# Eight cores, a chain of attentions and feed-forward layers: one branch per engine for all phases, and the second attention's first products inside the first's end

## Chip, cores and metric

The kernel runs on the 8 cores of one Trainium2 chip. The metric is the device time in microseconds (us) of the slowest core. Cores 2b and 2b+1 compute batch b: the even core the tiles 0 to 4 of the sequence, the odd core tiles 5 to 7 and what those need of earlier tiles. A tile is 128 tokens. No core sends data to another. Engines: TensorE (PE, its weight loads PEld), VectorE (DVE), ScalarE (ACT), GpSimd (POOL), and SyncE (SP), which issues transfers.

## What is computed

The input x has 4 batches of 1024 tokens with 128 channels. Cut to what matters:

```
xn = layernorm(x)
x  = x + attn0(xn) + ffn0(xn)      # attn0: 16 heads of 8, rope, full softmax; ffn0: fp6 blocks of 32
xn = layernorm(x)
x  = x + attn1(xn) + layers(xn)

attn1: q,k,v = silu(x Wq), silu(x Wk), silu(x Wv); beta = sigmoid(x Wb); q,k of norm 1
       o_t = (q_t . state) * sigmoid(x Wf - dt_bias);  state = A*state + beta_t k_t v_t^T   (16 heads of 64)
       out = (rmsnorm(o) * sigmoid(x Wg + bg)) Wo
layers, six times: x = local_attention(shift(x)) + x      # windows of 32, rotary, q and k of norm 1
                   x = (a * gelu(gate)) W2 + x            # a, gate = layernorm(shift(x)) W1 + b1
```

## The kernel before

There are four phases, each a function that writes a program for every engine: `l0_phase` (first attention and its feed-forward), `l1_attn_phase` (the second attention, a scan turned into products by tiles), `l1_ffn_phase` (the six layers) and `store_phase`. Each opens an `nc.Block()`, and at the end of a block all engines meet at a barrier. Inside a block each engine calls `by_plan` (L91): it waits for the transfer of one number, `part`, loads it (L96), and branches (L97) to the program of `PLANS[0]` (even cores) or, the far side, of `PLANS[1]` (odd cores). The odd cores' plan has `queries` 8, `first` 3, `states` the tiles 0 to 4, `outs` the tiles 5 to 7. So an engine branches up to four times, and always after the part of a phase that both plans share.

`l0_phase`. The shared part projects all 8 tiles to q, k, v and turns the keys (`keep_k` on ScalarE L449). VectorE ends it with L812, which waits for ScalarE's exponentials L455 and L456; those are already behind ScalarE's branch. Then, behind the branch, per query tile: scores (TensorE L610), their maxima (VectorE L819), the scores again with the maximum taken off (L623), exponentials (ScalarE L513), values (TensorE L635). Each tile ends in a serial chain that runs during the next tile: `keep_o` (L492), `turn_o` (L643), `divide` (L837), `turn_out` (L648), `keep_out` (L497), `project` (L654, L655), `residual` (L845), `norm2` (ends in L750), `turn_xn2` (L659), `keep_xn2` (L502, writes XN, the second attention's input), and GpSimd's copy of XN to XA (L409, the layers' input). For the last tile (`last`) nothing runs beside this chain.

`l1_attn_phase`. VectorE clears the state (L1223). TensorE computes the beta products of all tiles (L1160), then keys and values of each state tile (`project`, L1081) into the PSUM banks PB and PA; ScalarE takes them (`keep_kv`: silu L994, square L1002), VectorE sums the squares and takes the inverse root (`sums` L1238, `norms` L1250), GpSimd scales the values (L961), and TensorE accumulates the state (L1119). ScalarE's tables for sigmoid and silu are loaded in turn (1.28 us each).

`l1_ffn_phase`. VectorE clears a part of kT (L1925) and multiplies rotary tables (L1938), TensorE projects (L1706), VectorE rotates (L1948, L1949), ScalarE squares (L1540), and so on, by an order written out by hand in `second_part`. SP loads the weights of layer 1 first.

`store_phase`. ScalarE copies each output tile of XA (L2174), TensorE turns it (L2184), VectorE adds X (L2193), SP stores it (L2202).

Of the kernel before, what the change touches and what calls it, by code (L numbers as in the profile page):

```python
# [24 lines left out]
P = 128  # L25
# [225 lines left out]
def l0_phase(nc, io, keep):  # L251
# [3 lines left out]
    with ExitStack() as ctx:  # L255
# [3 lines left out]

        wqkv = sb("wqkv0", [P, 3 * C])  # L260
        bqkv = sb("bqkv0", [P, 3 * C])
        wo = sb("wo0", [P, C])
# [13 lines left out]

# [3 lines left out]
        qkv = sb("qkv0", [P, 3 * C])  # L280
        t1, t2 = sb("ropea", [P, 2 * C]), sb("ropeb", [P, 2 * C])
        hi, mid = sb("hi", [P, 2 * C], BF16), sb("mid", [P, 2 * C], BF16)
        Ktok = sb("Ktok", [P, HEADS, SLOT], BF16)
        Qtok = sb("Qtok", [P, NT, HEADS, SLOT], BF16)

        kT = sb("kT0", [P, NCH, T], BF16)
        qTm = sb("qTm", [P, NCH, P], BF16)
        qTe = sb("qTe", [P, NCH, P], BF16)
# [4 lines left out]
        PT = sb("PT0", [P, RING, NT, P])  # L293
# [8 lines left out]

        pS = ps("pS", [P, BANKS, 512])
        pE = ps("pE", [P, BANKS, NT // 2, P])
# [3 lines left out]
        oh = pM[:].rearrange("p (h d) -> p h d", d=32)  # L308
        pP = pS[:, 0, 0:3 * C]
# [10 lines left out]
        s = {n: sem("l0_" + n) for n in names}  # L320
        block = ctx.enter_context(nc.Block())
# [8 lines left out]
        @block.sync  # L330
        def _(sp):
# [22 lines left out]
        @block.gpsimd  # L354
        def _(pool):
# [56 lines left out]
            by_plan(pool, keep, follow)  # L412

        @block.scalar
        def _(act):
# [110 lines left out]
            def follow(plan):  # L526
                last = plan.queries - 1
                tables()
                keep_q(1)
                keep_qe(0)  # L530
                for i in range(plan.queries):
                    tile(i, last)
                keep_xn2(last - 1)
                keep_o(last)
                keep_out(last)
                keep_xn2(last)

            by_plan(act, keep, follow)

        @block.tensor  # L540
        def _(pe):
# [158 lines left out]
            def follow(plan):  # L700
# [17 lines left out]
                for part in range(2):  # L718
                    values(last, QUADS - 1, part)
                turn_xn2(last - 1)  # L720
                pe.wait_ge(s["xn2_kept"], last)
                turn_o(last)
                turn_out(last)
                project(last)
                turn_xn2(last)
                pe.wait_ge(s["xn2_kept"], plan.queries)

            by_plan(pe, keep, follow)
# [23 lines left out]
        @block.vector  # L752
        def _(dve):
# [125 lines left out]
            def follow(plan):  # L879
# [10 lines left out]
                divide(last, ch)  # L890
                residual(last, ch)
                for step in range(4):
                    norm2(last, ch, step)
                dve.wait_ge(s["xn2_turned"], plan.queries)

            by_plan(dve, keep, follow)


def l1_attn_phase(nc, io, keep):
# [3 lines left out]
    with ExitStack() as ctx:  # L903
# [36 lines left out]
        s = {n: sem("l1_" + n) for n in names}  # L940
        block = ctx.enter_context(nc.Block())
# [6 lines left out]
        @block.gpsimd  # L948
        def _(pool):
            pool.wait_ge(w_in, ATTN1_IN)  # L950

            def follow(plan):
                none, outs, _ = counts(plan)
                for n in range(none):
# [27 lines left out]
            by_plan(pool, keep, follow)  # L982

        @block.scalar
        def _(act):
            act.wait_ge(w_in, ATTN1_IN)

            def follow(plan):
                none, outs, _ = counts(plan)
                def keep(n, dst, ready, kept, func, bank=PB):  # L990
# [13 lines left out]
                def keep_qkv(m):  # L1004
# [16 lines left out]
                    square(n, ks, "k_kept", sqb, "sqk")  # L1021
                    if n > 0:
# [11 lines left out]
                def keep_kv(n):  # L1034
# [3 lines left out]
                    keep(n, twoK[n % 2], "k_ready", "k_kept", ACT.Silu)  # L1038
                    if n > 1:
# [7 lines left out]
                act.activation(bt[:, 0:none + outs].rearrange("p n h -> p (n h)"), PD[:, 1, 0:(none + outs) * HEADS],  # L1047
# [3 lines left out]
                keep_qkv(0)  # L1051
                gates(0)
# [13 lines left out]
            by_plan(act, keep, follow)  # L1066

        @block.tensor
        def _(pe):
# [3 lines left out]
            def follow(plan):  # L1073
                none, outs, shift = counts(plan)
                def project(m, n, k, bias, done, free, parts=(0, 1), bank=PB):
# [86 lines left out]
                if none:  # L1162

                    pe.wait_ge(s["st_zeroed"], 2)
                    pe.matmul(PC[:, 0, :], zeros[:, 0:P], zeros[:], start=True, stop=False, skip_group_check=True)
                for n in range(none):
                    project(n, n, 1, None, "k_ready", ("k_kept", n - 1) if n else None)
                    if n > 1:
                        accumulate(n - 2)
                    project(n, n, 2, None, "v_ready", ("v_kept", n - 1) if n else None, bank=PA)  # L1170
# [1164 lines left out]
```

## Time and profile before

| | us |
|---|---|
| median of 3 runs (1066.66 to 1069.44) | 1067.38 |
| the profiled execution | 1068.64 |
| its span on the slowest core, core 3 | 1066.8 |
| spans of the odd cores | 1064.2 to 1066.8 |
| spans of the even cores | 1045.6 to 1047.8 |
| on core 3: L492, copy of the attention's outputs | 0.59 |
| L502, copy of one XN | 0.28 |
| L1223, clearing St and zeros | 0.91, 0.27 |

The page is of core 3. TensorE is busy 841.2 us (79%), VectorE 847.0 (79%), ScalarE 611.7 (57%), GpSimd 337.0 (32%). The boundaries of the phases on core 3: the first branch of the working engines at 61 us, the second attention from 311, the layers from 441, the store from 1061. Where a row says "issue" the engine stood idle and waited for nothing that the profile shows. A row's first number is its start, the second how long it or its merged group took.

### The profile page before, as it was taken

The numbers are of one execution on the slowest core, as the hardware profiler recorded it, in microseconds if no ns is written. First come the engines' busy times: TensorE is split into PE (matmuls) and PEld (weight loads), VectorE is DVE, ScalarE is ACT, GpSimd is POOL, SyncE is SP. The second block draws the span as 40 slices with busy tenths as digits, with TensorE's granted clock in tenths as the row PEclk, the third lists the DMA queues.
The fourth block names the chain that finished last, engine by engine and source line by source line (L and its number), as shares of the span: only waits on it lengthen the run. The fifth ranks groups of instructions, "written<-read, shape, count | busy, mean of one in ns | idle before, by whom it ended". The sixth has DMA issues, their size and how long they took to land. (4 is left out here: it accounts for less than half of the span.)

```text
span 1066.8 us, 24922 instructions; the slowest of 8 cores (1045.6 to 1066.8 us)
## 1 busy us (share of the span) xinstructions
PE 841.2 (79%) x9825; PEld 567.3 (53%) x9825; DVE 847.0 (79%) x1791; ACT 611.7 (57%) x1123; POOL 337.0 (32%) x610
## 2 busy tenths in 40 slices
PE   1658888778859888456889898778889898989874
PEld 0314655555644566224656666545566566656663
DVE  6979888889436686665998999778899999989962
ACT  1655776777826652143566666556566676666651
POOL 7068810000002321255323332342333234323410
PEclk9999999999979998677999999989999999999995
DMA  5500000000000000211131153025212511522110
GB/s 165 150 2 1 3 2 2 2 3 2 3 3 1 1 2 1 92 51 40 44 77 42 40 141 76 5 52 142 66 41 82 132 47 41 145 64 51 41 41 8
DMA packets 35253, 50.74 MB, mean 48 GB/s; under 512 B 6960, under 2 KB 19502, under 8 KB 34350
## 3 DMA queue, kind: packets, MB, share of 16 engines
q1 hardware_dynamic: 28358, 38.46, 14.2%
q10 hardware_dynamic: 6760, 10.48, 3.1%
q8 instruction: 84, 1.38, 0.5%
q14 instruction: 51, 0.42, 0.1%
HBM read 21.45 MB, written 0.20 MB: 20 GB/s over the span
## 5 line engine op out<-in xcount | busy, mean ns | idle before, releaser
L1706 PE MATMUL PR<-Wqkv,XA 128*128 128x512 f32 x320 | 181.6, 652 | 39.1 <-ACT sqa L1540 15.2
L819 DVE TENSOR_REDUCE mxh<-pS 128x1 f32<-128x512 f32 x256 | 159.1, 684 | 20.1 <-PE pS L610 15.7
L513 ACT ACTIVATE PT<-pE 128x512 f32<-128x512 f32 x256 | 135.2, 608 | 35.5 <-PE pE L623 34.6
L1458 POOL TENSOR_TENSOR qc<-qc,t2q 128x512 f32<-128x512 f32 x52 | 65.1, 1273 | 232.7 <-DVE t2q L1949 226.7
L623 PE MATMUL pE<-qTe,kT 64*128 64x128 bf16 x1024 | 83.6, 223 | 7.7 <-ACT PT L513 7.1
L1706 PEld LDWEIGHTS PR<-Wqkv,XA 128*128 128x128 f32 x320 | 51.1, 200 | 63.3 <-issue 59.6
L1458 POOL TENSOR_TENSOR kc<-kc,t2k 128x512 f32<-128x512 f32 x54 | 69.1, 1299 | 45.8 <-DVE t2k L1949 45.7
L635 PE MATMUL pO<-PT,Vaug 128*9 128x128 f32 x2048 | 69.0, 278 | 0.0
L1570 ACT ACTIVATE kT<-PS 64x512 f32<-64x512 f32 x108 | 63.9, 592 | 8.8 <-PE PS L1722 5.9
L1777 PE MATMUL PO<-V,TP 128*32 128x128 f32 x1664 | 57.1, 278 | 14.8 <-POOL V L1492 10.8
L610 PE MATMUL pS<-kT,qTm 64*128 64x512 bf16 x128 | 48.2, 440 | 22.4 <-DVE mxh L819 16.8
L623 PEld LDWEIGHTS pE<-qTe,kT 64*128 64x128 bf16 x1024 | 56.8, 96 | 15.7 <-ACT PT L513 12.9
L1580 ACT ACTIVATE E<-E 128x512 f32<-128x512 f32 x52 | 32.6, 626 | 55.0 <-DVE E L2018 55.0
L610 PE MATMUL pS<-kT,Ktok 64*128 64x512 bf16 x128 | 44.8, 415 | 17.1 <-DVE mxh L819 17.0
L1788 PEld LDWEIGHTS PM<-oT,Wo 128*128 128x128 f32 x416 | 50.4, 192 | 13.2 <-issue 11.7
L409 POOL COPY XA<-XN 64x128 f32<-64x128 f32 x10 | 2.9, 286 | 172.0 <-ACT XN L502 171.7
L1803 PE MATMUL PF<-xnT,W 128*128 128x128 f32 (+1 forms) x312 | 51.9, 306 | 6.2 <-ACT G L1596 2.6
L1803 PEld LDWEIGHTS PF<-xnT,W 128*128 128x128 f32 (+1 forms) x312 | 39.7, 190 | 31.8 <-ACT G L1596 24.5
L1748 PE MATMUL PS<-kT,qT 128*32 128x128 f32 x1664 | 56.2, 276 | 0.0
L1777 PEld LDWEIGHTS PO<-V,TP 128*32 128x32 f32 x1664 | 43.0, 110 | 24.5 <-POOL V L1492 11.1
L635 PEld LDWEIGHTS pO<-PT,Vaug 128*9 128x9 f32 x2048 | 50.4, 92 | 7.8 <-issue 1.6
L1748 PEld LDWEIGHTS PS<-kT,qT 128*32 128x32 f32 x1664 | 42.2, 109 | 22.4 <-issue 22.4
(297 smaller groups left out, 2034.2 us busy)
## 6 DMA issues: line engine op xcount, KB each, us to landing
V<-V SPq DMA_DIRECT2D x156, 128.0 KB, 2.4
V<-V SPq DMA_DIRECT2D x104, 64.0 KB, 2.1
Wqkv<-in_L_ffn_Wqkv ACTq DMA_DIRECT2D x4, 1536.0 KB, 6.8
Wqkv<-in_L_ffn_Wqkv SPq DMA_DIRECT2D x2, 1536.0 KB, 9.0
Wo<-in_L_ffn_Wo ACTq DMA_DIRECT2D x4, 512.0 KB, 10.8
W<-in_L_ffn_W ACTq DMA_DIRECT2D x4, 341.0 KB
Wo<-in_L_ffn_Wo SPq DMA_DIRECT2D x2, 512.0 KB, 9.9
W<-in_L_ffn_W SPq DMA_DIRECT2D x2, 341.0 KB
```

Of the source, the lines that this page charges most:

```text
L513: act.activation(PT[:, (n * HEADS + h) % RING, 4 * part:4 * part + 4], pE[:, e % BANKS], ACT.Exp, scale=SCALE0).then_inc(s["exp_done"], 1)
L610: pe.matmul(pS[:, j % BANKS, :], twoQ[n % 2][r, h // 2, :], kT[r, h // 2, a * 512:a * 512 + 512], start=True, stop=True).then_inc(s["s_rea ...
L623: mm = pe.matmul(pE[:, e % BANKS, j % 4, :], kT[r, h // 2, j * P:j * P + P], qTe[r, h // 2, :], start=True, stop=True)
L635: mm = pe.matmul(pO[r:r + D0 + 1, q, :], Vaug[:, j, h, :], PT[:, (n * HEADS + h) % RING, j, :], start=(j == 0), stop=(j == NT - 1), skip_g ...
L819: dve.tensor_reduce(mxh[:, h, a:a + 1], pS[:, j % BANKS, :], AX_X, ALU.max).then_inc(s["max_done"], 1)
L1458: ins = pool.tensor_tensor(dst, dst, halves(t2[:])[:, :, e, :], ALU.add)
L1570: ins = act.activation(kT[r, a, 4 * h:4 * h + 4, WINDOW + P * u:WINDOW + P * u + P], chunks(PS[r, h, :]), ACT.Copy)
L1706: pe.matmul(PR[:, h, :], tile(XA, n), Wqkv[:, l % 2, c:c + 512], start=True, stop=True)\
L1748: mm = pe.matmul(PS[r:r + WINDOW, g, (c % 4) * P:(c % 4) * P + P], qT[:, c, r:r + WINDOW], kT[:, :, c, k:k + D1], start=False, stop=(c % 4 ...
L1777: mm = pe.matmul(PO[r:r + WINDOW, (c % 4) * P:(c % 4) * P + P], TP[:, c, r:r + WINDOW], V2[:, i[n] % 2, w, :, c, :], start=True, stop=True ...
L1788: mm = pe.matmul(yA, Wo[:, steps[n][0] % 2, c, :], oT[:, c, :], start=(c == 0), stop=(c == NCH - 1))
L1803: mm = pe.matmul(fwide[0:w, k, :], W1[:, steps[m][0] % 2, first + c:first + c + w], xnT[:], start=True, stop=True)
```

## The change

All phases share one block and no barrier stands between them. TensorE, ScalarE and VectorE branch as their first act, and their programs for a part hold all phases. GpSimd still does the shared part first and branches once behind it; SP issues the shared transfers first and branches once, ahead of the loads of layer 1. What the barriers kept apart, buffers of one phase laid over those of another, is now kept by waits on the earlier phase's semaphores (`l0[...]`, `l1[...]`), and buffers are laid out in another order.

The last query tile's chain leaves `l0_phase` and is interleaved with the second attention's first products. Their banks change for it: values go to PD in place of PA. The beta products are made for the first 7 tiles and, later, for the last. The store turns XA's halves in place, without ScalarE's copies.

```
     def program(plan):                      # TensorE; the others alike
         l0["pe"](pe, plan)
         l1["pe"](pe, plan)
         ffn["pe"](pe, plan)
         store["pe"](pe, plan)
     by_plan(pe, keep, program)
...
 # l1_pe
+                def turn_back():
+                    l0_pe["turn_o"](last)
+                    l0_pe["turn_out"](last)
+                def last_inputs():
+                    l0_pe["turn_xn2"](last)
+                    pe.wait_ge(l0["xn2_kept"], last + 1)
+                    pe.matmul(PA[:, 0, 0:HEADS], XN[:, last, :], wb[:], start=True, stop=True).then_inc(s["b_ready"], 1)
+                for part in range(2):
+                    l0_pe["values"](last, QUADS - 1, part)
+                l0_pe["turn_xn2"](last - 1)
+                pe.wait_ge(l0["xn2_kept"], last)
+                pe.wait_ge(l0["exp_done"], 2 * HEADS * plan.queries)
+                pe.wait_ge(l0["max_done"], 2 * HEADS * plan.queries)
-                for n in range(none + outs):
+                for n in range(last):
                     mm = pe.matmul(PD[:, 1, n * HEADS:n * HEADS + HEADS], XN[:, n, :], wb[:], start=True, stop=True)
                 mm.then_inc(s["b_ready"], 1)
...
                 for n in range(none):
                     project(n, n, 1, None, "k_ready", ("k_kept", n - 1) if n else None)
+                    if n == 0:
+                        turn_back()
+                        pe.wait_ge(s["b_kept"], 1)
                     if n > 1:
                         accumulate(n - 2)
-                    project(n, n, 2, None, "v_ready", ("v_kept", n - 1) if n else None, bank=PA)
+                    project(n, n, 2, None, "v_ready", ("v_kept", n - 1) if n else None, bank=PD)
+                    if n == 0:
+                        l0_pe["project"](last)
+                        pe.wait_ge(s["st_zeroed"], 2)
+                        pe.matmul(PC[:, 0, :], zeros[:, 0:P], zeros[:], start=True, stop=False, skip_group_check=True)
+                    if n == 1:
+                        last_inputs()
...
 # l1_act, in keep_kv(n)
                     keep(n, twoK[n % 2], "k_ready", "k_kept", ACT.Silu)
+                    if n == 0:
+                        l0_act["keep_out"](last)
...
-                    keep(n, twoV[n % 2], "v_ready", "v_kept", ACT.Silu, PA)
+                    keep(n, twoV[n % 2], "v_ready", "v_kept", ACT.Silu, PD)
+                    if n == 0:
+                        l0_act["keep_xn2"](last)
...
                 keep_qkv(0)
+                act.wait_ge(s["b_ready"], 2)
+                act.activation(bt[:, last], PA[:, 0, 0:HEADS], ACT.Sigmoid).then_inc(s["b_kept"], 1)
                 gates(0)
...
 # l1_dve
+                l0_dve["divide"](last, l0_ch)
+                for x in (St, zeros):
+                    dve.memset(x[:], 0.0).then_inc(s["st_zeroed"], 1)
+                l0_dve["residual"](last, l0_ch)
+                for step in range(4):
+                    l0_dve["norm2"](last, l0_ch, step)
...
 # ffn_dve, the memset moved behind the branch
+                dve.wait_ge(l1["y_kept"], len(plan.outs))
+                dve.memset(kT[0:D1, 1], 0.0).then_inc(s["zeroed_too"], 1)
...
 # ffn_sp, ahead of the loads of layer 1
+                sp.wait_ge(l1["g_ready"], 2 * outs)
+                sp.wait_ge(l1["qd_ready"], outs)
+                sp.wait_ge(l1["w_ready"], 2 * outs)
...
 # store_pe
+                    pe.wait_ge(f["xa_kept"], plan.before[plan.steps.index((DEPTH - 1, t, True))] + 1)
+                    if k > 1:
+                        pe.wait_ge(added, k - 1)
                     for half in (0, 1):
+                        r = halfrows(half)
+                        mm = pe.transpose(place(k)[:, half], placed(XA, half, t - plan.first), ident[r, r])
+                    mm.then_inc(ready, 1)
```

In the order of instructions, TensorE between the first and the second attention. Before, the last tile's chain stands whole, and behind the barrier the odd cores jump to the beta products of all 8 tiles:

```order
L635 MATMUL pO<-PT,Vaug 9x128 x31
L659 MATMUL pM<-ident,xn 128x128 [waits l0_xn2_ready]
L643 MATMUL pM<-ident,xn 128x128 [waits l0_o_kept,l0_xn2_kept]
L643 MATMUL pM<-ident,xn 128x128 x3
L648 MATMUL pM<-ident,xn 128x128 [waits l0_att_ready]
L650 MATMUL pM<-ident,u 128x128 [waits l0_xd_kept]
L654 MATMUL pM<-wo,xn 128x128 [waits l0_out_kept]
L655 MATMUL pM<-wdT,xn 128x128
L659 MATMUL pM<-ident,xn 128x128 [waits l0_xn2_ready]
L99 UNCONDITIONAL_BRANCH [waits l0_xn2_kept]
```

After, the same place on an odd core (L634 to L646 and L650 are the chain's steps, L1175 and L1166 the beta products, L1079 keys into PB and values into PD):

```order
L650 MATMUL pM<-ident,xn 128x128 [waits l0_xn2_ready]
L1175 MATMUL PD<-wb,XN 128x16 [waits l0_max_done,l0_exp_done,l0_xn2_kept]
L1079 MATMUL PB<-W,XN 128x512 x2
L634 MATMUL pM<-ident,xn 128x128 [waits l0_o_kept]
L639 MATMUL pM<-ident,xn 128x128 [waits l0_att_ready]
L641 MATMUL pM<-ident,u 128x128 [waits l0_xd_kept]
L1079 MATMUL PD<-W,XN 128x512 [waits l1_b_kept]
L645 MATMUL pM<-wo,xn 128x128 [waits l0_out_kept]
L1188 MATMUL PC<-zeros 128x512 [waits l1_st_zeroed]
L1079 MATMUL PB<-W,XN 128x512 [waits l1_k_kept] x2
L650 MATMUL pM<-ident,xn 128x128 [waits l0_xn2_ready]
L1166 MATMUL PA<-wb,XN 128x16 [waits l0_xn2_kept]
```

The beta and key products have moved ahead of the chain's turn, the value product between its turn and its projection, and tile 1's products ahead of its last transpose.

ScalarE at the same place, after (L1041 is the first sigmoid of the betas, L977 silu, L492, L493 and L497 the copies of the chain):

```order
L487 ACTIVATE xn<-pO 128x512 [waits l0_o_ready]
L497 ACTIVATE XN<-pM 128x128 [waits l0_xn2_turned]
L1041 ACT_TABLE_LOAD [waits l0_s_ready]
L1041 ACTIVATE bt<-PD 128x112 [waits l1_b_ready]
L977 ACT_TABLE_LOAD
L977 ACTIVATE ks<-PB 128x512 [waits l1_k_ready] x2
L492 ACTIVATE xn<-pM 128x128 [waits l0_out_turned]
L493 ACTIVATE xn<-pM 128x128
L985 ACTIVATE sqb<-ks 128x1024 [waits l1_k_kept]
L977 ACTIVATE vs<-PD 128x512 [waits l1_v_ready] x2
L497 ACTIVATE XN<-pM 128x128 [waits l0_xn2_turned]
```

The last two copies of the chain stand behind silu's copies of tile 0, and the last XN ahead of tile 1's.

VectorE at the end of the kernel on an odd core, before and after:

```order
L2057 SCALAR_TENSOR_TENSOR XA<-PF,ffn_cols,XB 64x128
L99 UNCONDITIONAL_BRANCH
L2188 UNCONDITIONAL_BRANCH [waits barrier_Pool_Activation_PE_DVE_SP_release]
L96 TENSOR_LOAD part [waits part_in]
L96 ISA x2
L97 COMPARE_AND_BRANCH
L2193 TENSOR_TENSOR X<-turned,X 128x128 [waits z_ready] x5
L97 UNCONDITIONAL_BRANCH
L2193 TENSOR_TENSOR X<-turned,X 128x128 [waits z_ready] x3
```

```order
L2088 SCALAR_TENSOR_TENSOR H<-PF,ffn_cols,G 128x128
L2088 SCALAR_TENSOR_TENSOR H<-PF,ffn_cols,G 85x128
L2098 SCALAR_TENSOR_TENSOR XA<-PF,ffn_cols,XB 64x128 [waits f_yf_ready]
L2098 SCALAR_TENSOR_TENSOR XA<-PF,ffn_cols,XB 64x128
L2234 TENSOR_TENSOR X<-turned,X 128x128 [waits z_ready] x3
```

Barrier, load and branch are gone from between the layers' last addition and the final ones.

## Rows read from the trace of the kernel before

**Rows 1.** Spans of the cores: time from first to last instruction, mean granted clock

```profile
core 0: 1046.3 us, clock 0.952
...
core 3: 1066.8 us, clock 0.945
```

**Rows 2.** Busy time by stretch: us, PE, PEld, DVE, ACT, POOL, clock, DMA share, GB/s

```profile
448.70:1061.00 612.30, 513.16 (x5474) 350.35 (x5472) 510.34 (x974) 357.14 (x626) 214.60 (x410) 0.95 0.26 66
```

**Rows 3.** Timeline of core 3 at the first branch: start, us, engine, line, operation, idle before

```profile
59.99 1.03 ACT L449 ACTIVATE kT<-pM 128x1024 bf16<-128x1024 bf16 x1 [0.34 <-PE pM L565]
...
63.47 0.22 ACT L455 ACTIVATE neA<-alog 128x16 f32<-128x16 f32 x1 [2.45 <-issue]
...
63.97 0.17 DVE L812 TENSOR_SCALAR neAF<-neAF 128x8 f32<-128x8 f32 x1
...
65.51 1.03 PE L610 MATMUL pS<-kT,qTm 64*128 64x512 bf16 x3 [5.56 <-issue]
...
67.66 16.84 DVE L819 TENSOR_REDUCE mxh<-pS 128x1 f32<-128x512 f32 x28 [3.52 <-issue]
```

**Rows 4.** Timeline of core 0, an even core, at the same place: TensorE

```profile
60.14 1.03 PE L610 MATMUL pS<-kT,qTm 64*128 64x512 bf16 x3 [2.15 <-issue]
```

**Rows 5.** Core 3's start: three rows of the timeline, and busy time of a stretch

```profile
2.98 0.29 DVE L733 BATCH_NORM_STATS2 st<-X 128x6 f32<-128x128 f32 x1 [1.57 <-DMA X<-in_x]
...
5.64 5.13 DVE L750 TENSOR_SCALAR xn<-X,mv,rs 128x128 f32<-128x128 f32 x1
...
14.04 0.45 PE L548 MATMUL pS<-ident,xn 128*128 128x128 f32 x1 [14.04 <-DMA fbias<-in_L_ffn_bias]
...
2.00:14.00 12.00, 0.00 (x0) 0.00 (x0) 7.36 (x15) 0.02 (x1) 8.86 (x4) 1.00 0.41 111
```

**Rows 6.** Timeline of core 3 between the two attentions

```profile
297.79 3.68 PE L635 MATMUL pO<-PT,Vaug 128*9 128x128 f32 x128
...
303.34 0.26 DVE L837 RECIPROCAL rden<-pM 128x16 f32<-128x16 f32 x1 [3.98 <-PE pM L643]
...
305.71 0.29 DVE L845 TENSOR_TENSOR xn<-pM,bsum 128x128 f32<-128x128 f32 x1 [1.78 <-PE pM L655]
...
309.28 0.34 DVE L750 TENSOR_SCALAR xn<-xn,mv,rs 128x128 f32<-128x128 f32 x1
...
315.74 3.60 PE L1160 MATMUL PD<-wb,XN 128*128 128x16 f32 x16 [5.59 <-issue]
...
325.34 1.22 DVE L1238 TENSOR_REDUCE ss<-sqb 128x16 f32<-128x1024 f32 x1 [12.39 <-ACT sqb L1002]
325.58 1.88 PE L1081 MATMUL PB<-W,XN 128*128 128x512 f32 x4
...
326.64 0.60 ACT L994 ACTIVATE qs<-PB 128x512 f32<-128x512 f32 x1 [0.26 <-PE PB L1081]
...
328.13 1.06 ACT L1002 ACTIVATE sqa<-qs 128x1024 f32<-128x1024 f32 x1
...
329.22 1.22 DVE L1238 TENSOR_REDUCE ss<-sqa 128x16 f32<-128x1024 f32 x1
```

**Rows 7.** Busy time by stretch there, columns as in rows 2

```profile
301.50:306.00 4.50, 2.01 (x11) 1.18 (x11) 0.84 (x3) 1.22 (x4) 0.57 (x2) 1.00 0.00 0
...
315.70:319.30 3.60, 3.56 (x17) 3.52 (x17) 0.00 (x0) 0.00 (x0) 0.00 (x0) 0.50 0.03 7
```

**Rows 8.** Timeline of core 3 from the second attention into the layers: VectorE

```profile
440.80 0.29 DVE L1263 TENSOR_TENSOR X<-PD,X 128x128 f32<-128x128 f32 x1 [6.74 <-PE PD L1140]
...
442.56 4.54 DVE L1925 MEMSET kT<- 64x5376 f32 x1 [1.47 <-issue]
...
448.68 0.69 DVE L1948 TENSOR_TENSOR qc<-PR,t_cos_q 128x512 f32<-128x512 f32 x1
```

**Rows 9.** Timeline of core 3 at the end: VectorE

```profile
1060.11 0.71 DVE L2057 SCALAR_TENSOR_TENSOR XA<-PF,ffn_cols,XB 64x128 f32<-64x128 f32 x2 [1.74 <-PE PF L1821]
...
1064.58 0.29 DVE L2193 TENSOR_TENSOR X<-turned,X 128x128 f32<-128x128 f32 x1 [0.38 <-PE turned L2184]
```

More of the change, by code:

```diff
@@ L410, in follow, with l0_act @@
                             .then_inc(s["xa_set"], 1)
-            by_plan(pool, keep, follow)
-        @block.scalar
-        def _(act):
+            then(follow)
+        def l0_act(act, plan):
             def keep_w():
@@ L532, in follow, with l0_pe @@
                     tile(i, last)
[L533 to L541, printed above, removed]
+            keep["l0_act"] = {"keep_o": keep_o, "keep_out": keep_out, "keep_xn2": keep_xn2}
+            follow(plan)
+        def l0_pe(pe, plan):
             pe.wait_ge(s["ident_set"], 2)
@@ L717, in follow @@
                     tile(i, last)
[L718 to L728, printed above, removed]
+            keep["l0_pe"] = {"values": values, "turn_o": turn_o, "turn_out": turn_out, "project": project,
+                             "turn_xn2": turn_xn2}
+            follow(plan)
         def statistics(dve, ch, tiles):
@@ L889, in follow @@
                     tile(i, last)
[L890 to L896, printed above, removed]
+                reached[plan.first] = ch.n
+            reached = {}
+            keep["l0_dve"] = {"divide": divide, "residual": residual, "norm2": norm2, "ch": ch, "reached": reached}
+            follow(plan)
+        return {"sp": l0_sp, "pool": l0_pool, "act": l0_act, "pe": l0_pe, "dve": l0_dve}
 def l1_attn_phase(nc, io, keep):
@@ L1176, in follow @@
                     accumulate(none - 1)
+                else:
+                    l0_pe["project"](last)
                 project_v(0)
+                if not none:
+                    last_inputs()
                 project_gates(0)
@@ L1214, in follow, with l1_dve @@
                     out(c)
-            by_plan(pe, keep, follow)
-        @block.vector
-        def _(dve):
+            follow(plan)
+        def l1_dve(dve, plan):
+            l0_dve = keep["l0_dve"]
             ch = Chain(dve, s["v_chain"])
-            dve.wait_ge(w_in, ATTN1_IN)
-            for x in (St, zeros):
-                dve.memset(x[:], 0.0).then_inc(s["st_zeroed"], 1)
-            dve.wait_ge(s["st_zeroed"], 2)
             def follow(plan):
@@ L1324, in follow @@
                 add_y(outs - 1)
-            by_plan(dve, keep, follow)
+            follow(plan)
+        return {"pool": l1_pool, "act": l1_act, "pe": l1_pe, "dve": l1_dve}
 def l1_ffn_phase(nc, io, keep):
@@ L1677, in follow, with ffn_pe @@
                     (second_part if plan.first else first_part)(n)
[L1679 to L1682 removed]
+            follow(plan)
+        def ffn_pe(pe, plan):
             pe.wait_ge(consts, FFN_IN)
@@ L1919, in follow, with ffn_dve @@
                     (second_part if plan.first else first_part)(n)
-            by_plan(pe, keep, follow)
-        @block.vector
-        def _(dve):
-            dve.memset(kT[0:D1, 1], 0.0).then_inc(s["zeroed_too"], 1)
+            follow(plan)
+        def ffn_dve(dve, plan):
             dve.wait_ge(consts, FFN_IN)
@@ L2172, in follow @@
                 for k, t in enumerate(plan.outs):
+                    pe.wait_ge(f["xa_kept"], plan.before[plan.steps.index((DEPTH - 1, t, True))] + 1)
+                    if k > 1:
+                        pe.wait_ge(added, k - 1)
                     for half in (0, 1):
-                        act.activation(tile[halfrows(half), k, :], placed(XA, half, t - plan.first), ACT.Copy)\
-                           .then_inc(copied, 1)
-            by_plan(act, keep, follow)
-        @block.tensor
@@ L2180, in _ @@
-        def _(pe):
-            def follow(plan):
-                for k, t in enumerate(plan.outs):
-                    pe.wait_ge(copied, 2 * k + 2)
-                    pe.transpose(turned[:, k, 0:P], tile[:, k, :], ident[:]).then_inc(ready, 1)
-            by_plan(pe, keep, follow)
-        @block.vector
-        def _(dve):
+                        r = halfrows(half)
+                        mm = pe.transpose(place(k)[:, half], placed(XA, half, t - plan.first), ident[r, r])
+                    mm.then_inc(ready, 1)
@@ L2190, in follow, with store_dve @@
+            follow(plan)
+        def store_dve(dve, plan):
             def follow(plan):
@@ L2192, in follow, with store_sp @@
                     dve.wait_ge(ready, k + 1)
-                    dve.tensor_tensor(X[:, t, :], turned[:, k, 0:P], X[:, t, :], ALU.add).then_inc(added, 1)
-            by_plan(dve, keep, follow)
-        @block.sync
-        def _(sp):
+                    x = X[:, t, :].rearrange("p (a c) -> p a c", a=2)
+                    dve.tensor_tensor(x, place(k), x, ALU.add).then_inc(added, 1)
+            follow(plan)
+        def store_sp(sp, plan):
             def follow(plan):
@@ L2203, in follow @@
                 sp.wait_ge(stored, 16 * len(plan.outs))
-            by_plan(sp, keep, follow)
+            follow(plan)
+        return {"pe": store_pe, "dve": store_dve, "sp": store_sp}
 def build(nc, io):
```

192 lines of the change are left out of this document (124 added, 68 removed).

## The prediction, made before the result was known

> **What bounds the kernel now.** I read the spans of the cores first. The odd cores, which take the second half of a sequence, set the time: core 3 runs 1066.8 us, core 0 1046.3 us [rows 1]. So everything below is about an odd core, and what an even core gains cannot show until the odd ones have lost 20.5 us. The stretches of core 3 come next: in the long last stage, 448.7 to 1061, TensorE is busy 513 and VectorE 510 of 612 us [rows 2], and the change moves nothing inside it. What it touches are the seams, where the timeline shows how long each engine stands still between stages. There are four: inside the first attention's start (61 to 67.7), first to second attention (301 to 325), second attention to the six layers (441 to 449), and the end (1061 to 1067). At each I ask which engine resumes last in work that others need, and how early that same work could start if no engine branched.
>
> **Seam 1, the first branch.** ScalarE ends its last key copy at 59.99 + 1.03 = 61.02 [rows 3]. Then three engines branch: ScalarE's first exponential stands at 63.47, VectorE ends L812 after it and starts its maxima at 67.66, TensorE's first score product stands at 65.51. All of the following 17 us are VectorE's maxima, so VectorE's start counts. Without branches ScalarE goes on at about 61.05. From its first exponential to the end of L812's second operation it is 64.14 - 63.47 = 0.67, so L812 ends at 61.8; TensorE's first product, begun at 61.1, is there by then. The maxima start at about 61.85: gain 67.66 - 61.85 = **5.8 us**. The bound from below is 2.4, ScalarE's own pause, if VectorE and TensorE stalled for another reason. Against that stands an even core, whose part is the nearer side of the branch: TensorE pauses 2.15 us there and not 5.56 [rows 4]. The pause is the jump and its distance. Of the jump the Trainium skill says (Runtime: NRT & Kernel Launch, Instruction fetch mechanics) that a taken branch outside the fetched pages has to wait for a fetch by DMA; the two cores agree with that.
>
> **What the one branch costs now.** Each of TensorE, ScalarE and VectorE branches before its first work. The part's number is the first transfer, ahead of the first tile of x, which was in use at 2.98 [rows 5]; I take 2.98 for it too. VectorE then needs at most 3.5 us for the branch (64.14 to 67.66), TensorE 4.5 us (61.02 to 65.51) [rows 3]. TensorE is ready at 7.5 and waits for the last bias until 14.04 anyway. VectorE starts its first normalization near 7 in place of 2.98; its 2.7 us of small steps (2.98 to 5.64) end near 9.7, and its output L750 is held to 10.77 already now [rows 5]. So the price is nothing, covered by the weights' transfer; that cover has about 3.3 us left for VectorE (10.77 against 14.04) and 6.5 for TensorE. If the cover is gone, each further us is a us of the kernel.
>
> **Seam 2, first to second attention.** Now: TensorE's last values end at 301.47, the last tile's chain (copy out, turn, divide, turn, project, residual, normalize) ends at 309.62, then barrier and branch, 3.6 us of beta products from 315.74 and the first key products behind them, and VectorE's first sums at 325.34 [rows 6]. After the change VectorE's order is divide, two memsets, residual, the four steps of norm2, sums. I follow what it waits for:
> - 301.47: ScalarE copies the outputs (0.59) and the last but one XN (0.28): 302.35.
> - 14 beta products. Now 16 cost 3.60 at clock 0.50, 0.225 each [rows 6, 7]; at full clock half: 1.6. To 303.95.
> - Key product of tile 0, 4 passes: 1.88 at full clock [rows 6], 1.75 until the last can be followed. To 305.7.
> - Turn back, 0.7 with the wait: the divide starts at 306.45.
> - From divide to residual it is 305.71 - 303.34 = 2.37 now. Between lies the value product, 1.7, which hides a copy of 0.45: 3.6. Residual at 310.05. The two memsets (0.91 + 0.27) end at 308.3, beside this.
> - Residual to normalized output: 309.62 - 305.71 = 3.9. To 313.95; sums directly behind, since the squares of tile 0 are done by 309.2 (sigmoid at 304.2, table load 1.28, keys 305.6 to 306.8, two copies for the old chain, square).
>
> The gain is 325.34 - 313.95 = 11.4. From there the state tiles run in a loop of VectorE's sums, GpSimd's scaling and TensorE's accumulation, which moves along as a whole: ScalarE must have tile 1's square by 317.9 (313.95 + 3.9, the distance of VectorE's sums of tiles 0 and 1 now), and after its wait for the last XN (314.7) it needs what lies between its first key copy of tile 1 and that square's end, 329.19 - 326.64 = 2.55 [rows 6], so 317.25. Two things are queued behind new waits: ScalarE's keys of tile 1 behind the last XN copy, costing nothing by that 0.65 us, and the gates of the first output tile behind the last beta, an extra sigmoid on 16 columns, 0.2 us on the path. Net **11.2 us**. The bounds: if TensorE ran the whole chain at the low level of its clock (granted clock 0.50, 1.2 GHz, in the rows), the beta, key and value products cost 1.6 + 1.7 + 1.7 more, gain 6.2. I take the full clock because the granted clock was 1.00 from 301.5 to 306, when TensorE was busy 2.0 of 4.5 us, and stood at 0.50 only after the standstill in which the change now puts work [rows 7].
>
> The Trainium skill has a rule that could speak against this (TensorE: Matmul & The Clock Gate, the HAM clock gate): an array that has stood idle comes back at the lower of two levels, 1.2 in place of 2.4 GHz. The row of 301.5 to 306 speaks against its biting here; with it at its worst the gain would be the 6.2.
>
> **Seam 3, into the layers.** VectorE adds the last output until 441.09, then starts a memset of 4.54 us only at 442.56, then tables, then the first rotation at 448.68 [rows 8]. That rotation reads TensorE's product, and its row shows no wait for it, so VectorE alone counts: without the barrier the memset starts at 441.15, gain **1.4 us**. TensorE's and ScalarE's own branches were already hidden behind that memset. Zero is the lower bound. Above, only what GpSimd's own branch holds back could add, and its first steps of this stage wait for VectorE. SP now loads layer 1 sooner, once the tables it overwrites are read; nobody waits for it.
>
> **Seam 4, the end.** XA is final at 1060.82; then come barrier, branch and ScalarE's copies, and VectorE's third addition ends at 1064.87 [rows 9]. After: two half transposes straight from XA (0.47 for one of today's, some 0.65 for the pair), then the addition, 0.29: 1060.82 + 0.1 + 0.65 + 0.3 = 1061.87. Tiles 5 and 6 go ahead of it. Gain **3.0 us** (2.4 to 3.3); issue and landing, 1.9, stay.
>
> **Sum.** 5.8 + 11.2 + 1.4 + 3.0 = 21.4 us. The profiled execution took 1068.64 around a span of 1066.8; its span would become 1045.4 and its time 1047.2. The median of the runs shown is 1.3 below that execution, so 1067.4 - 21.4 = **1046.0 us**. The even cores stay below it: they have 20.5 us in hand and gain too.
>
> **Rivals.**
> 1. *Straight code also pauses.* The stall at a seam would be code fetching at a stage's start, not only the jump, and TensorE, VectorE and ScalarE would keep the even core's 2.15 us. For it: that pause exists on the near side too. Against it: its row holds a load, a compare and a branch, which also go. Price: 2.2 in seam 1, 2.2 in seam 2, 1.4 in seam 3, 1.2 in seam 4, 7 us: 1053. Chance 0.08.
> 2. *The low clock in seam 2*, 5 us: 1051. Chance 0.12.
> 3. *More than the sum:* TensorE keeps its clock beyond the seam into stretches where it now re-enters cold, and the first layer's start tightens. Up to 5: 1041. Chance 0.10.
> 4. *Slower.* The jump of all engines now falls where transfers hold the DMA queues 41% of the time from 2 to 14 us [rows 5], and not into the quiet of 61 us. If a far fetch waits behind those, TensorE or VectorE starts late. This decides against the change only if the first product, now at 14.04, comes after 14.04 + 21.4 = 35.4 us; the fetch would need over 28 us where it now needs 4.5. At 45 us it gives 1077. By the same page of the Trainium skill the fetches have their own DMA queue; no row here shows one under load. Chance 0.03, with 0.02 more for a late start that merely eats the gain.
> 5. *It doesn't do what it says:* the new waits tie the stages so that the old chain's end merely moves. Then seam 2 gives nothing: 1057. The order of instructions speaks against it. Chance 0.03.
>
> **How the numbers follow.** The forecast's own range, with the bounds of seams 1, 3 and 4 at likely sizes, is 1043 to 1049, chance 0.62. Rivals 1 to 3 hold 0.30 and spread by some us about their figures; about two thirds of that lies within 1041 to 1053, which makes 0.82. A measurement here can tell about 0.3%, 3.2 us. Faster by over that: 0.95; within: 0.02; slower: 0.03.
>
> **What would show it.** On an odd core: maxima from about 62; VectorE's first sums from about 308 (314 less 5.8), the last addition of the second attention near 424, VectorE's first rotation near 430, XA final near 1042.5 and the last addition 1 us behind. The first product should still stand at 14. Wrong steps would show as: first product late (rival 4), gaps put down to "issue" at the seams (1), key and value products of 3.4 us at clock 0.50 (2). It would be wrong altogether if the layers' stage, 612 us of it, changed its length by a per cent, which I expect it not to, since its order is the same.

## The result, and the profile after

The changed kernel takes 1055.34 us, the median of 4 runs (1052.64 to 1057.53), against 1067.88 for the kernel before, run beside it. The ratio is 0.9881, 95% interval 0.9851 to 0.991: faster by 1.2%, well beyond the 0.3% that can be told from no change. The forecast was 1046.0 with a range of 1041 to 1053, so the sign was right, the size was not: the gain is 12.5 us where 21.4 were forecast, and the time lies above the range.

The profiled execution took 1056.63 us around a span of 1054.8 on core 3. The spans of all cores (time from first to last instruction, mean granted TensorE clock), which answer to [rows 1]:

```profile
core 0: 1030.5 us, clock 0.959
core 1: 1050.5 us, clock 0.953
core 2: 1028.7 us, clock 0.960
core 3: 1054.8 us, clock 0.945
...
core 5: 1045.1 us, clock 0.957
...
core 7: 1051.0 us, clock 0.947
```

Two things are to be seen. Core 5 gained what was forecast for an odd core (1065.1 to 1045.1, 20.0 us), core 3 only 12.0. And the odd cores, which stood within 2.6 us of each other before (1064.2 to 1066.8), now spread over 9.7 us, while the kernel's time is that of the slowest. In the four runs the slowest odd core is at 1054.8, 1050.8, 1055.7 and 1052.2, the fastest odd core at 1045.1, 1049.0, 1050.0 and 1049.0, so the spread is 9.7, 1.8, 5.7 and 3.2 us. The first of them is the profiled one. Core 3 ends last only there; in the other three it stands at 1049.0 to 1050.0. What the profile shows on core 3 alone is therefore not what the kernel loses in every run, and a stretch is worth more to the argument where all four odd cores show it. Even the run whose odd cores lie within 1.8 us ends 5.4 us above the 1045.4 that the forecast gave for the span.

Where did core 3's time go? I cut both traces at the same eight events. Each event's rows stand in [rows 3, 5, 6, 8, 9] or in the fences below. The third column is what the change gained on the stretch, the fourth what the prediction made of it.

| stretch of core 3 | before, us | after, us | gain | forecast |
|---|---|---|---|---|
| start to first TensorE product | 14.04 | 18.08 | -4.04 | 0 |
| to the first maximum (seam 1) | 53.62 | 47.60 | 6.02 | 5.8 |
| to the end of the last values product | 233.81 | 235.55 | -1.74 | 0 |
| to the second attention's first sums (seam 2) | 23.87 | 13.37 | 10.50 | 11.4 |
| first sums to the fourth tile's sums | 14.23 | 15.97 | -1.74 | 0 |
| to the last addition of the attention | 101.23 | 100.86 | 0.37 | -0.2 |
| to the layers' final XA (seam 3 and the layers) | 619.31 | 619.39 | -0.08 | 1.4 |
| to the last addition (seam 4) | 4.47 | 1.59 | 2.88 | 3.0 |
| to the end of the span | 2.22 | 2.39 | -0.17 | 0 |
| sum | 1066.8 | 1054.8 | 12.0 | 21.4 |

The forecast's 11.2 for seam 2 is 11.4 up to the first sums less 0.2 for an extra sigmoid behind them. Seams 1, 2 and 4 gave 19.4 of 20.2 us. Of the 9.4 us that are missing, 4.0 lie at the start, 1.7 in the first attention's tiles, 0.9 in seam 2, 1.7 in the second attention's first tiles, 1.5 at seam 3 and in the layers; some small terms go the other way.

**Seam 1.** Timeline of core 3 after: start, duration, engine, line, operation, idle before.

```profile
63.93 1.03 ACT L444 ACTIVATE kT<-pM 128x1024 bf16<-128x1024 bf16 x1 [0.33 <-PE pM L556]
...
64.86 0.21 ACT L450 ACTIVATE neA<-alog 128x16 f32<-128x16 f32 x1
...
65.06 1.01 PE L601 MATMUL pS<-kT,qTm 64*128 64x512 bf16 x3 [1.16 <-issue]
65.68 1.89 DVE L802 TENSOR_REDUCE mxh<-pS 128x1 f32<-128x512 f32 x3
```

ScalarE goes from its last key copy straight to the exponential (63.93 + 1.03 = 64.96, against a pause of 2.45 in [rows 3]); TensorE's 5.56 us of "issue" are 1.16, and VectorE's 3.52 are gone. The maxima start 65.68 - 63.93 = 1.75 us after the copy's start; before it was 67.66 - 59.99 = 7.67.

**Seam 4.** Timeline of core 3 after, at the end, against [rows 9]:

```profile
1050.82 0.72 DVE L2098 SCALAR_TENSOR_TENSOR XA<-PF,ffn_cols,XB 64x128 f32<-64x128 f32 x2 [1.74 <-PE PF L1862]
...
1052.00 0.37 PE L2224 MATMUL turned<-ident,XA 64*128 64x64 f32 x2 [0.81 <-DVE X L2234]
1052.41 0.29 DVE L2234 TENSOR_TENSOR X<-turned,X 128x128 f32<-128x128 f32 x1 [0.36 <-PE turned L2224]
```

XA is final at 1051.54; two half turns and one addition follow, and nothing else.

### The profile page after: what moved, and what is told of

It reads as the page before. It is cut to its first block, busy times and chain, and to the rows that moved or that the text cites. A ratio compares the mean times of both kernels' runs of the same rounds, so it can differ in the third digit from the quotient of the medians.

```text
span 1054.8 us, 24844 instructions; the slowest of 8 cores (1028.7 to 1054.8 us)
## 1 busy us (share of the span) xinstructions
PE 840.4 (80%) x9828; PEld 567.4 (54%) x9828; DVE 842.8 (80%) x1791; ACT 609.2 (58%) x1118; POOL 336.3 (32%) x610
## 4 chain that ended last, share of the span: by engine, by line
DVE 36%; PE 31%; ACT 14%; POOL 8%; issue 8%; DMA 1%; SPq 1%; ACTq 0%; DVEq 0%; POOLq 0%
DVE mxh L802 7%; PE pO L626 4%; PE PF L1844 3%; PE pS L601 3%; DVE ss L2006 3%; DVE qc L1989 3%; PE PO L1818 3%; ACT sqb L1579 3%; DVE kc L2043 3%; ACT sqa L1579 2%; ACT L1635 2%; PE PR L1747 2%; PE PF L1862 2%; DVE XA L2098 2%; DVE kc L1989 2%
## 5 line engine op out<-in xcount | busy, mean ns | idle before, releaser
L626 PE MATMUL pO<-PT,Vaug 128*9 128x128 f32 x2048 | 71.2, 283 | 0.0
L601 PE MATMUL pS<-kT,qTm 64*128 64x512 bf16 x128 | 49.1, 451 | 15.5 <-DVE mxh L802 14.2
```

Of the source, the lines that this page charges most:

```text
L601: pe.matmul(pS[:, j % BANKS, :], twoQ[n % 2][r, h // 2, :], kT[r, h // 2, a * 512:a * 512 + 512], start=True, stop=True).then_inc(s["s_rea ...
L626: mm = pe.matmul(pO[r:r + D0 + 1, q, :], Vaug[:, j, h, :], PT[:, (n * HEADS + h) % RING, j, :], start=(j == 0), stop=(j == NT - 1), skip_g ...
```

## Comparisons in place of experiments

No further kernel was run on the chip: only the kernel before and the changed one were, so there is no run that undoes a single part. What follows rests on comparisons that the two traces hold in themselves. Eight cores run the same program; the even ones take the near side of every branch and the odd ones the far side, and each trace has four of each. A cause proposed for core 3 has to show, or be absent, on the other cores too. That is weaker than an experiment: it tells where a time sits and what goes with it, and does not prove what would happen without it. Each part ends with what stays open.

### The start: far branch, near branch

The forecast set the price of branching first at nothing, because the weights' transfer would hide it: TensorE ready at 7.5, held to 14.04 by the last bias anyway. The rival was a late start by a code fetch held up among the start's transfers. First the changed kernel's core 0, an even core, then core 3; the rows are each engine's first ones and TensorE's first product.

Timeline of core 0, after:

```profile
2.76 1.28 ACT L417 ACT_TABLE_LOAD   x1 [2.76 <-DMA part<-in_part]
...
3.10 0.48 DVE L738 MEMSET pO<- 128x512 f32 x1 [3.10 <-issue]
...
12.13 0.45 PE L539 MATMUL pS<-ident,xn 128*128 128x128 f32 x1 [12.13 <-DMA fbias<-in_L_ffn_bias]
```

Timeline of core 3, after:

```profile
8.10 0.48 DVE L738 MEMSET pO<- 128x512 f32 x1 [8.10 <-issue]
...
8.10 1.28 ACT L417 ACT_TABLE_LOAD   x1 [8.10 <-issue]
...
18.08 0.45 PE L539 MATMUL pS<-ident,xn 128*128 128x128 f32 x1 [18.08 <-DMA fbias<-in_L_ffn_bias]
```

The even core's engines begin at about 3 us, when the part's number has landed; the odd core's at 8.1, and on cores 1, 5 and 7 ScalarE begins at 6.36, 5.95 and 6.12. VectorE's first instruction stands at 3.10 on core 0 and at 6.8 to 8.1 on the odd cores. So the far side costs ScalarE 3.2 to 5.3 us and VectorE 3.7 to 5.0 at the start. But the engines' own lateness is not what TensorE waits for: the row of its first product names the last bias in both cores. The cover held for the engines and gave way for the transfer. SP's issues on core 3 (start, duration) show why:

```profile
3.93 0.43 SPq L336 DMA_DIRECT2D bqkv<-in_L_attn_bq  x1
4.41 3.13 SPq L336 DMA_DIRECT2D bqkv<-in_L_attn_bk  x1
...
8.53 0.43 SPq L338 DMA_DIRECT2D fbias<-in_L_ffn_bias  x1
```

An issue takes 0.43 us; this one took 3.13, and the last bias was issued at 8.53. Before, on core 3:

```profile
4.40 0.43 SPq L339 DMA_DIRECT2D bqkv<-in_L_attn_bk  x1
...
5.82 0.43 SPq L341 DMA_DIRECT2D fbias<-in_L_ffn_bias  x1
```

What falls into the same stretch is the fetch of code. The table of DMA queues has queues of the kind "instruction" (packets, MB, share of 16 engines' time). Core 3 after, from 3 to 5 us:

```profile
q1 hardware_dynamic: 397, 0.24, 55.3%
q14 instruction: 2, 0.02, 17.0%
```

Core 5 after, the same stretch:

```profile
q14 instruction: 2, 0.02, 2.5%
```

Core 3 before, at the old first branch, 64 to 68 us:

```profile
q14 instruction: 2, 0.02, 1.5%
q8 instruction: 1, 0.02, 1.5%
```

Two packets at 17.0% of 16 engines in 2 us are 0.170 x 32 = 5.4 us, 2.7 us each. The same two packets took 0.025 x 32 / 2 = 0.4 us each on core 5, and in the quiet of 64 to 68 us, where the queues held nothing else to speak of, 0.015 x 64 / 2 = 0.5. By the same sum they took 0.8 us each on core 1 (4.8%) and 1.0 on core 7 (6.5%), so 2.7 is the extreme of four cores. On core 0 the changed kernel has no instruction packet in its first 20 us. All cores side by side:

| core | side | SP's longest issue among the biases, us | last bias issued, before to after | first product, before to after |
|---|---|---|---|---|
| 0 | near | 0.43 | 5.84 to 5.84 | 12.0 to 12.1 |
| 1 | far | 1.37 | 5.82 to 7.16 | 11.6 to 15.2 |
| 2, 4, 6 | near | 0.43 | 5.83 to 5.83 (core 2) | 12.8 to 10.9 (core 2), 11.9 to 11.6 (core 4), 11.0 to 10.9 (core 6) |
| 3 | far | 3.13 | 5.82 to 8.53 | 14.0 to 18.1 |
| 5 | far | 0.85 | 5.84 to 6.45 | 11.6 to 11.9 |
| 7 | far | 1.38 | 5.81 to 7.25 | 14.4 to 14.5 |

SP does not branch here; it issues the same list as before. Its issues are held on all four far cores and on none of the four near ones (0.43 for each bias there). That the far jumps' fetches and SP's held issues come together is shown, by four cores against four. The Trainium skill has the fetch (Runtime: NRT & Kernel Launch, Instruction fetch mechanics: a taken branch whose target isn't in the current window of pages forces a fetch by DMA before execution goes on); the packets on the far cores alone agree with that. The same page of the Trainium skill has each sequencer drive a DMA queue of its own. The traces show queues of the kind "instruction", and on core 3 that did not keep two packets from taking 2.7 us each, nor SP's issues from being held, while the transfers of weights ran.

Open: which holds which. The packets of code may delay SP's, or both may queue behind the weights' transfers. The later part of the delay, from issue to landing of the last bias (9.5 us on core 3 against 8.2 before), varies from core to core without the change too: cores 3 and 7 started at 14, cores 1 and 5 at 11.6 before, and the near core 2 starts 1.8 us sooner with the same issues. The later issue explains 2.7 of core 3's 4.0 us and 1.3 of core 1's 3.7; the rest is later landing. Core 7's last bias is issued 1.4 us later and its first product comes only 0.15 later. So the late issue is tied to the change by four cores against four, while the part of the 4.0 us that is the change's own is not shown. Exchanging the two sides of the branch, so that the odd cores fall through, would have told it; so would branching behind the shared part. Neither was tried.

### The second attention's first tiles: a new standstill

The forecast was that this loop "moves along as a whole". On all four odd cores it became longer, by the same amount:

| core | first to fourth sums, before | after | TensorE idle ahead of the first accumulation, after | accumulation and value product behind it, after |
|---|---|---|---|---|
| 1 | 14.22 | 15.91 | 2.83 | 317.26 to 321.92: 4.66 |
| 3 | 14.23 | 15.97 | 2.84 | 320.75 to 325.46: 4.71 |
| 5 | 14.23 | 15.95 | 2.84 | 312.07 to 316.75: 4.68 |
| 7 | 14.23 | 15.84 | 2.83 | 318.00 to 322.59: 4.59 |

The first accumulation of core 3 before:

```profile
331.39 1.15 PE L1119 MATMUL PC<-vp,ks 128*64 128x64 f32 x32 [0.50 <-POOL vp L961]
```

The rows of core 3, timeline after:

```profile
320.75 1.25 PE L1117 MATMUL PC<-vp,ks 128*64 128x64 f32 x32 [2.84 <-POOL vp L944]
...
321.93 3.53 PE L1079 MATMUL PD<-W,XN 128*128 128x512 f32 x4
...
325.50 0.60 ACT L977 ACTIVATE vs<-PD 128x512 f32<-128x512 f32 x1 [0.74 <-PE PD L1079]
...
327.11 1.15 PE L1117 MATMUL PC<-kp,qs 128*64 128x64 f32 x32
...
330.57 1.22 DVE L1271 TENSOR_REDUCE ss<-sqa 128x16 f32<-128x1024 f32 x1 [2.32 <-ACT sqa L985]
```

and the windows of core 3 after (us, then busy time and count of PE, PEld, DVE, ACT, POOL, granted clock, DMA share, GB/s):

```profile
318.00:321.00 3.00, 0.25 (x8) 0.26 (x10) 2.80 (x7) 0.43 (x1) 1.90 (x1) 1.00 0.01 3
321.00:325.00 4.00, 4.00 (x36) 2.32 (x31) 2.58 (x12) 2.63 (x4) 1.63 (x1) 0.58 0.02 4
```

The chain is this. The change lays the first products so far ahead that TensorE is done with the tiles 0 and 1 and the key product of tile 2 at 317.9, while VectorE, bound to the old chain until 314.6, gives the first scaled values only for 320.75. Between them TensorE stands 2.84 us. Then its granted clock is 0.58 over the next 4 us, near the lower of its two levels (1.2 and 2.4 GHz, 0.50 and 1.00 in the rows), and the accumulation and the four value products together take 4.7 us; the same pair at full clock, one round later, takes 330.17 - 327.11 = 3.06. That is 1.6 us, and the fourth sums come 1.7 us late: the value copy, the second accumulation, the key copy and its square all stand behind that product, as the rows show.

Before, TensorE had been at the low level too, but in the betas and the first keys, ahead of VectorE's first sums, and waited only 0.50 to 0.75 us at its first accumulation; its loop then ran at 3.1 us for the pair. So the change moved the cold stretch out of the seam and into the loop. On core 3 the granted clock stays at 1.00 through the standstill, the 32 matmuls of the accumulation take 1.25 us, near the 1.15 of full clock, and the value product behind them is the slow one; on core 7 the accumulation already takes 1.98. The rule that the prediction had weighed (the Trainium skill, TensorE: Matmul & The Clock Gate, the HAM clock gate: an array that stood idle comes back at the lower level) agrees with the trace in this: the lower level follows the standstill on all four cores, at a place where the prediction did not look, though on core 3 the first matmuls still ran at nearly full rate.

Rival: the loop is longer because its ends were tied by new waits and not by the clock. Against it: the value product waits for nothing in its row and still takes 3.53 us for four passes in place of 1.98; and the amount is the same on four cores whose other stretches differ by 4 us. What was not tried is a kernel that fills the 2.84 us, say with the value product of tile 2 ahead of the first accumulation. Whether the 1.7 us would then come back is therefore argued, not shown.

### Seam 2 itself

Timeline of core 3 after, the rows on the chain that ends in the first sums:

```profile
301.30 0.60 ACT L487 ACTIVATE xn<-pO 128x512 f32<-128x512 f32 x1 [2.66 <-PE pO L626]
...
302.12 1.74 PE L1175 MATMUL PD<-wb,XN 128*128 128x16 f32 x14 [0.63 <-ACT XN L497]
...
303.70 2.89 PE L1079 MATMUL PB<-W,XN 128*128 128x512 f32 x4
...
306.38 1.06 PE L634 MATMUL pM<-ident,xn 128*128 128x128 f32 x4
...
307.48 0.26 DVE L820 RECIPROCAL rden<-pM 128x16 f32<-128x16 f32 x1 [8.36 <-PE pM L634]
...
310.76 0.29 DVE L828 TENSOR_TENSOR xn<-pM,bsum 128x128 f32<-128x128 f32 x1 [1.36 <-PE pM L646]
...
314.34 0.35 DVE L734 TENSOR_SCALAR xn<-xn,mv,rs 128x128 f32<-128x128 f32 x1
314.60 1.21 DVE L1271 TENSOR_REDUCE ss<-sqb 128x16 f32<-128x1024 f32 x1
```

and the window around it, in the same columns as above:

```profile
300.00:310.00 10.00, 8.70 (x77) 5.40 (x66) 1.72 (x4) 6.20 (x11) 0.57 (x2) 0.83 0.01 2
```

The forecast's steps can be laid beside this from the values' end on (301.23 now, 301.47 in the working): betas 1.74 for 1.6, key product 2.89 for 1.75, divide 6.25 us behind the values for 4.98, residual 3.28 behind the divide for 3.6, sums 3.84 behind the residual for 3.9. So 1.3 us more ahead of the divide, where the key product ran part of its time at the lower level, and 0.4 less behind it: 13.37 us for 12.48. Rival 2, the low clock in seam 2, was right in kind and came at 1.3 us of its 5, on two cores of four. On cores 1 and 5 the first key product took its full-clock time (1.96 us on core 1), and the stretch from the values' end to the first sums is 12.02 us on both, 0.5 shorter than worked out; on core 7, where the key product took 3.53, it is 13.72.

### Seam 3: not a barrier's pause

The prediction put the 1.47 us of "issue" ahead of VectorE's clearing of kT [rows 8] on the barrier. A branch can't be in it: in the kernel before, this clearing stands ahead of VectorE's load and branch, and the change moved it behind. Timeline of core 3 after:

```profile
431.43 0.29 DVE L1296 TENSOR_TENSOR X<-PD,X 128x128 f32<-128x128 f32 x1 [6.61 <-PE PD L1138]
431.78 0.95 POOL L1481 MEMSET V<- 32x1024 f32 x1 [29.71 <-DVE X L1296]
432.79 4.58 POOL L1483 MEMSET kT<- 64x5376 f32 x1
432.97 4.54 DVE L1971 MEMSET kT<- 64x5376 f32 x1 [1.25 <-PE PR L1747]
```

The barrier is gone, and 1.25 of the 1.47 us are still there, on all four odd cores (1.25 on each). VectorE's first rotation comes 7.65 us behind the last addition's start, where it came 7.88 behind before (448.68 - 440.80), so the seam gave 0.2 us of the forecast's 1.4. The trace of the kernel before would have shown why not to trust that reading. GpSimd there, timeline of core 3 before:

```profile
441.39 0.95 POOL L1438 MEMSET V<- 32x1024 f32 x1 [30.31 <-POOLq L903]
442.39 4.58 POOL L1440 MEMSET kT<- 64x5376 f32 x1
```

GpSimd crossed the same barrier and began at 441.39, 0.30 us after the last addition's end. The barrier had cost 0.2 to 0.3 us, not 1.47. In both kernels VectorE's clearing starts 0.17 or 0.18 us behind GpSimd's second one (442.56 and 442.39, 432.97 and 432.79), so behind the end of GpSimd's first. That VectorE's clearing is held while GpSimd clears V fits both traces; a start-up of VectorE's own of 1.25 us that happens to equal GpSimd's step would fit too. Against such a start-up stands VectorE's clearing of St in the same trace, which begins 0.16 us behind the instruction ahead of it, with GpSimd idle. For a hold speaks the start of the kernel. On core 3 before, the clearing of Qtok on GpSimd is this row:

```profile
3.76 6.93 POOL L368 MEMSET Qtok<- 128x8192 bf16 x1
```

It ends at 10.69, and VectorE's L750, begun at 5.64, ends at 10.77 [rows 5]; the same normalization takes 0.35 us on core 3 after, where it begins at 11.09, behind that clearing. Against a hold in general, the two clearings of kT run side by side for 4.5 us. GpSimd's clearing of V put last would tell more. It was not tried, and the cause stays open.

### The first attention's tiles

On core 3 the tile phase between the first maximum and the last values product became 1.74 us longer, though no instruction of it was moved. On cores 1 and 7 it became 2.7 and 2.2 longer, on core 5 0.1 shorter. Two things are in it.

The first comes with the change. Seam 1 brings VectorE's tiles some 6 us closer to what GpSimd does beside them, since GpSimd's long run of products and scalings (it ends with L400 before, L396 after) did not move with them: it ends 68.6 us behind the first maximum on core 3 before, 74.6 after. Before, it is over when VectorE ends the maxima of the third tile and rounds their sums; now it runs beside that. Timeline of core 3 before, GpSimd cut to 134 to 140 us, and VectorE's first rounding:

```profile
133.75 2.52 POOL L400 TENSOR_TENSOR Wqkv<-Wqkv,before 128x128 f32<-128x128 f32 x6
...
136.66 0.20 DVE L828 CAST Qtok<-m 128x16 bf16<-128x16 f32 x1
```

The same after:

```profile
133.54 6.70 POOL L396 TENSOR_TENSOR Wqkv<-Wqkv,before 128x128 f32<-128x128 f32 x16
...
134.48 0.41 DVE L811 CAST Qtok<-m 128x16 bf16<-128x16 f32 x1
```

Seven short instructions of VectorE at this place (L827 to L832 and L848 before, L810 to L815 and L831 after) take 2.60 us together in place of 1.38 on core 3, and 0.9 to 1.05 us more than before on cores 1, 5 and 7. So about 1.2 of core 3's 1.74 us sit in work that VectorE now does beside GpSimd.

The second differs from core to core. The mean granted clock from 160 to 230 us fell on the cores 3 and 7 (0.98 before, 0.93 after on both), rose on core 1 (0.95 to 1.00) and was 1.00 in both on core 5. From first maximum to first sums, tiles and seam 2 together, core 5 gained 12.7 us, core 1 10.0, core 3 8.8 and core 7 8.3: more on the two cores whose clock is 1.00 after. Since two cores lost clock and one gained some, with the same instructions, I read this second part as the execution's chance and not as a result of the change; with one profile of each kernel that can't be settled. Core 3 had the late start and the lower clock in the same execution, core 5 neither, and this is most of the difference between their gains of 12.0 and 20.0 us.

## Why the prediction was wrong, point by point

- **Seam 1, 5.8 us: right.** 6.0 came, and 5.6 to 5.85 on the other odd cores by the same two events. The readings behind it (an even core pauses 2.15 us where an odd one pauses 5.56) hold; straight code shows 1.16 us of "issue" on TensorE there, and costs VectorE nothing, so rival 1 falls.
- **What the one branch costs, nothing: this step failed**, and it is the largest error in the profiled execution, 4.0 us on core 3 and 3.7 on core 1, but 0.3 and 0.15 on cores 5 and 7. The prediction looked for the price in the branching engines and found their cover large enough, as it was. It did not count the queue that everybody waits on. It took the last bias's landing at 14.04 as fixed, though the transfer behind that number is issued by SP during the very 3 us into which the change puts the code fetches of three engines. Rival 4 named this mechanism, fetches among the start's transfers, but priced it only as a lateness of TensorE and VectorE that must exceed 28 us to matter for the sign. Its small form, "a late start that merely eats the gain", got 0.02; what came on core 3 is a late start that eats a fifth of it. The check that the prediction gave, first product still at 14, failed and pointed to the place.
- **The first attention's tiles keep their length: this step failed**, and it was never written down. The forecast carried the 5.8 us of seam 1 through all tiles and priced the rest at nothing. It did not ask what stays where it was: GpSimd's run beside the tiles. VectorE's short instructions under it cost 0.9 to 1.2 us more on all four odd cores.
- **Seam 2, 11.2 us: right in its mechanism, 0.9 too high up to the first sums on core 3** (10.5 for 11.4), and about as much on core 7; cores 1 and 5 reached the sums 0.5 us sooner behind the values than worked out. The mis-sized term is the chain up to the divide, above all the first key product: 2.89 us for 1.75, at a granted clock of 0.83.
- **"From there the state tiles run in a loop that moves along as a whole": this step failed**, 1.7 us. The prediction checked that ScalarE would be in time for VectorE's second sums, and it was: 3.94 us between the first two sums against 3.88 before. It did not ask what TensorE does between its early products and the first accumulation. It stands still, and then is slow. The schedule it had worked out put the first key product at 303.95 and the first sums at 313.95, 10 us apart, where the keys had stood 6 us ahead of the sums before (315.74 + 3.60 to 325.34); how long TensorE then stands was not worked out.
- **Seam 3, 1.4 us: this step failed.** 0.2 came (-0.1 with the layers). "Issue" was read as barrier, and another engine that crossed the same barrier in 0.3 us was not looked at. The prediction gave zero as the lower bound, and what came lies near it.
- **Seam 4, 3.0 us: right**, 2.9.
- **The layers' stage keeps its length: right.** 619.3 and 619.4 us from the last addition of the attention to the final XA, with seam 3 in it.
- **The sum and the range.** Three misses stand on all four odd cores: 1.7 us in the second attention's first tiles, 1.2 at seam 3, 0.9 to 1.2 in the first attention's tiles, about 4 together. The rest varies by core and by run. The sum was worked out for one core, and the time is that of the slowest of four. In the profiled execution the start now differs between the odd cores by up to 6.2 us (11.9 to 18.1), where it differed by 2.8, and nothing later evens it out. A range that reached up for each seam's own bounds, but not for the start, was too narrow on the side where the kernel's time is a maximum over cores. The median gain of the four odd cores in the profiled executions, (13.7 + 15.5) / 2 = 14.6, is above the 12.0 of the slowest.

The chance of 0.95 for faster by over 0.3% was borne out.

## What to carry to other kernels

A branch at a kernel's start is not free because its engines wait for transfers anyway: beside the engines' own delay count that of transfers issued meanwhile, and who waits for those. When one engine's work moves earlier, ask which other engine's work stays and now runs beside it. When work is pulled ahead of a seam, look at the new gap between it and the work that stayed, since TensorE here paid for a standstill of 2.84 us with 1.6 us in what followed it. Before a pause marked "issue" is put down to a barrier, read when the other engines left that barrier.

## What the runs showed of the hardware that was not expected

- Two packets of code on an instruction queue took about 0.5 us each in a quiet stretch and 2.7 us each on core 3 between 3 and 5 us, among the start's transfers; in the same time one issue of SP's took 3.13 us in place of 0.43.
- After a standstill of 2.83 to 2.84 us, on each of four cores, TensorE's next 36 matmuls took 4.6 to 4.7 us, against 3.1 a round later.
- VectorE's casts of 128x16 to bf16 took 0.40 to 0.41 us while GpSimd ran its products (L396), against 0.20 to 0.21 for the same instructions with GpSimd idle.
- VectorE's clearing of kT began 0.17 to 0.18 us behind GpSimd's, with or without a barrier ahead of it, and 1.25 us after VectorE itself had become free.
- The odd cores of one execution of the changed kernel lay 9.7 us apart, those of another 1.8, against 2.6 in the profiled execution before.
